# Rotary queries in a recurrent transformer kernel: the half exchange moves from DMA to VectorE, with two result slots

### Which function is being tuned?

```python
q = _rmsnorm(x @ wq_a.T, q_a_ln_w) @ wq_b.T          # [8, 256, 32 heads, 64 plain + 64 rotary]
q_nope, q_pe = (q[..., :NOPE], q[..., NOPE:])
...
q_pe = _apply_rope(_deinterleave(q_pe), cos[None, :, None, :], sin[None, :, None, :])
...
# _apply_rope(x) = x * cos + _rotate_half(x) * sin;  _rotate_half swaps the halves, one with a minus
scores = jnp.einsum('bqhd,bkhd->bhqk', q_full, k_full) * softmax_scale     # causal, softmax, times v, wo
x = x + s * g                                                             # s: attention, g: gate
```

### Which lines change?

- `take_rope` writes the sine product straight to the other 64 partitions: instead of one product of 128 x 512 into `s.w`, two of 64 x 512, each read from one half and written to the other. `s.swap`, `swap_halves` and its semaphores go; `add_turned` waits for `roped` and adds `s.w`.
- `s.u` gets two slots per parity (`u % 2`), with a semaphore for each; `take_rope` waits for the stores of the unit before last and for the addition of the unit before (`q_added`).
- First stage: ACT issues the latent piece's stores; SP's load of the output weights moves behind the gate store of the odd tile; the rotary stores of a unit are issued in its own tile's round.
- Attention: the pieces move from `m % 4` = 0, 2, 3 to `m % 8` = 0, 1, 2 (first unit) and 3, 5, 6 (second), table `PIECE`; so `take_rope` moves from every even step to steps 0, 1, 3, 5 of 8, `add_turned` to 1, 2, 4, 6, the stores to 2, 3, 5, 7. ACT copies the latent piece between its second and third exponential of `m % 4 == 2`.
- The zeros are no longer two transfers from ACT at the start, but 26 of 768 KB from SP, one per step from entry 6 on.

```diff
+PIECE = {0: 0, 1: 1, 2: 2, 3: 0, 5: 1, 6: 2}
 def query_slots(s):
-    s.u, s.w, s.swap = (s.carve(2, 4 * P) for _ in range(3))
+    s.u = s.carve(2, 2, 4 * P)
+    s.w = s.carve(2, 4 * P)
     s.lat = s.carve(4 * P)
...
+    if not (isinstance(unit, int) and unit < 2):
+        dve.wait_ge(s.u_kept[par][i], (unit - i) * 32)
     if not (isinstance(unit, int) and unit == 0):
-        dve.wait_ge(s.u_kept[par], unit * 64)
+        dve.wait_ge(s.q_added, unit * 2 + (par - 1))
...
     v.tensor_tensor(u, q, over_e(s.tables_t[:, 0]), ALU.mult)
-    v.tensor_tensor(w, q, over_e(s.tables_t[:, 1]), ALU.mult).then_inc(s.roped, 1)
-def swap_halves(sp, s, unit, par):
-    sp.wait_ge(s.roped, unit * 2 + par + 1)
     for to, of in ((slice(0, P // 2), slice(P // 2, P)), (slice(P // 2, P), slice(0, P // 2))):
-        sp.dma_start(s.swap[to, par], s.w[of, par]).then_inc(s.swapped[par], 16)
+        last = v.tensor_tensor(w[to], q[of], over_e(s.tables_t[of, 1]), ALU.mult)
+    last.then_inc(s.roped, 1)
-def add_turned(pool, s, unit, par):
-    pool.wait_ge(s.swapped[par], unit * 32 + 32)
-    s.nc.gpsimd.tensor_tensor(s.u[:, par], s.u[:, par], s.swap[:, par], ALU.add).then_inc(s.q_added, 1)
+def add_turned(pool, s, unit, i, par):
+    pool.wait_ge(s.roped, unit * 2 + par + 1)
+    u = s.u[:, par, i]
+    s.nc.gpsimd.tensor_tensor(u, u, s.w[:, par], ALU.add).then_inc(s.q_added, 1)
...
     # first stage, SP, tiles 2i and 2i + 1
-                if i + 1 < NB:
-                    sp.wait_ge(foldo, i + 1)
-                    bring_wo(2 * i + 2)
-                    bring_wo(2 * i + 3)
                 for t in (2 * i, 2 * i + 1):
                     keep_gate(t)
-                    if t > UNITS_FROM:
...
+                    if t % 2 and i + 1 < NB:
+                        sp.wait_ge(foldo, i + 1)
+                        bring_wo(2 * i + 2)
+                        bring_wo(2 * i + 3)
                     if UNITS_FROM <= t < NT - 1:
-                        swap_halves(sp, s, t - UNITS_FROM, 0)
-                        swap_halves(sp, s, t - UNITS_FROM, 1)
+                        u = t - UNITS_FROM
+                        keep_rope_piece(sp, s, 0, u, 0, u)
+                        keep_rope_piece(sp, s, 0, u, 1, u)
...
     # attention, PE and DVE
-            if making(b) and m % 4 != 1:
+            if making(b) and m % 8 in PIECE:
                 w.piece(b, m, pair, e, first)
...
-            if making(b) and m % 2 == 0:
-                take_rope(dve, s, unit_of(b, m), m // 2 % 2, psum(6))
+            if making(b) and PIECE.get(m % 8, 2) < 2:
+                take_rope(dve, s, unit_of(b, m), of_entry(m) % 2, PIECE[m % 8], psum(6))
...
     # attention, SP and ACT
+    def blank_rows(sp, i):
+        n = NBLK // 3
...
+            sp.dma_start(rows[:, at:at + 3], zeros.unsqueeze(1).broadcast_to([P, 3, D])).then_inc(s.blank, 16)
...
-            act.wait_ge(s.zeros_ready, 1)
-            for rows in (s.xs, s.ys):
-                act.dma_start(rows.rearrange("(n p) h -> p n h", p=P),
-                              zeros.unsqueeze(1).broadcast_to([P, NBLK, D])).then_inc(s.blank, 16)
```

More of the change, by code:

```diff
@@ L165, in build @@
             "pieces_made", "rope_taken", "latent_piece_out", "q_added", "latent_piece_kept"))
[L166 to L167 removed]
+        s.u_kept = [[s.sem(f"rope_piece{par}_kept{i}") for i in range(2)] for par in range(2)]
         with ExitStack() as scope:
@@ L590, in _ @@
                     for par in range(2):
-                        take_rope(dve, s, t - UNITS_FROM, par, psum(par))
+                        take_rope(dve, s, t - UNITS_FROM, t % 2, par, psum(par))
             fold_rest(NB - 1)
@@ L753, in to_queries, with keep_rope_piece @@
     return s.queries[ds(pair, 1), :, u, row:row + 32, head].rearrange("o t r n -> (o r) t n")
-def keep_rope_piece(sp, s, pair, u, par):
+def keep_rope_piece(sp, s, pair, u, par, unit):
+    sp.wait_ge(s.q_added, unit * 2 + par + 1)
     for half in range(2):
@@ L842, in piece @@
                 pe.wait_ge(s.roped, unit * 2 + 2)
-            elif m in (6, 14) and not (first and m == 6):
-                pe.wait_ge(proj_used, b * 2 + (0 if m == 6 else 1))
+            elif m % 8 == 5 and not (first and m == 5):
+                pe.wait_ge(proj_used, b * 2 + (0 if m == 5 else 1))
             else:
                 pe.wait_ge(s.roped, unit * 2 + 1)
-            make_piece(pe, s, pair + 1, 4 * e + m // 4, part, psum(6))
+            make_piece(pe, s, pair + 1, 4 * e + of_entry(m), part, psum(6))
         def score(self, b, m, n):
@@ L1051, in act_step @@
             for hh in range(4):
+                if hh == 2 and making(b) and m % 4 == 2:
+                    latent_piece_leaves(act, s, unit_of(b, m), psum(6))
                 last = sc.activation(Pr[:, m % 4, hh, 0:w], scores_bank(m)[:, w * hh:w * hh + w], ACT.Exp,
@@ L1054, in act_step @@
             last.then_inc(expd, 1)
-            if making(b) and m % 4 == 3:
-                latent_piece_leaves(act, s, unit_of(b, m), psum(6))
         three = behind(3)
@@ L1090, in sp_step @@
                 bring_queries(sp, b + 1, ahead - 16, pair + e, 1 - e, b * 16 + m)
-        if making(b) and m % 2 == 0:
-            swap_halves(sp, s, unit_of(b, m), m // 2 % 2)
-        if making(b) and m % 4 == 2:
-            sp.wait_ge(s.q_added, unit_of(b, m) * 2 + 1)
-            keep_rope_piece(sp, s, pair + 1, 4 * e + m // 4, 0)
-        if m % 4 == 0 and (making(b) if m else making(b - 1)):
-            to, u = (pair + 1, 4 * e + m // 4 - 1) if m else (pair + e, 3 if e else 7)
-            sp.wait_ge(s.q_added, unit_of(b, m) * 2)
-            keep_rope_piece(sp, s, to, u, 1)
-            sp.wait_ge(s.l_out, unit_of(b, m))
-            keep_latent_piece(sp, s, to, u)
+        if making(b) and m % 8 in (2, 3, 5, 7):
+            of = m - m % 8 + (0 if m % 8 < 5 else 3)
+            par = 0 if m % 8 in (2, 5) else 1
+            keep_rope_piece(sp, s, pair + 1, 4 * e + of_entry(of), par, unit_of(b, of))
+            if par:
+                keep_latent_piece(sp, s, pair + 1, 4 * e + of_entry(of), unit_of(b, of))
+        if not making(b):
+            blank_rows(sp, (b - (NB - 2)) * 16 + m)
         if m == 6 and not first:
@@ L1115, in bring_queries @@
             sp.nop(nofuse=True)
-            for kept in (*s.u_kept, s.l_kept):
-                sp.wait_ge(kept, b * 256 + 64 * (m + 1))
+            sp.wait_ge(s.l_kept, b * 256 + 64 * (m + 1))
+            for kept in s.u_kept:
+                sp.nop(nofuse=True)
+                sp.wait_ge(kept[m % 2], b * 128 + 64 * (m // 2 + 1))
         sp.dma_start(QT[0:KC, m % QT_RING], s.queries[ds(pair, 1), 2 * e + m // 8, m % 8].rearrange(
             "o r h n -> (o r) h n")).then_inc(q_in[m % QT_RING], 16)
+    def blank_rows(sp, i):
+        n = NBLK // 3
+        if i == 0:
+            sp.wait_ge(s.zeros_ready, 1)
+        if i < 2 * n:
+            rows = (s.xs, s.ys)[i // n].rearrange("(n p) h -> p n h", p=P)
+            at = 3 * (i % n)
+            sp.dma_start(rows[:, at:at + 3], zeros.unsqueeze(1).broadcast_to([P, 3, D])).then_inc(s.blank, 16)
     def load(sp, t, par):
@@ L1153, in _ @@
         def _(dve):
-            take_rope(dve, s, 7, 0, psum(7))
-            take_rope(dve, s, 7, 1, psum(5))
+            take_rope(dve, s, 7, 1, 0, psum(7))
+            take_rope(dve, s, 7, 1, 1, psum(5))
             whole(dve, dve_step)
```

57 lines of the change are left out of this document (27 added, 30 removed).

### Where does the old version spend its time?

How to read it: one execution, slowest core, us unless ns; L and a number is a source line. 1 busy time by engine, 2 the same in 40 slices (tenths; PEclk the granted TensorE clock), 3 DMA queues, 4 the chain that set the end, 5 groups by cost and what they waited for, 6 DMA issues and landing times. The chain is left out here.

```text
span 1514.7 us, 24232 instructions
## 1 busy us (share of the span) xinstructions
PE 1322.6 (87%) x7286; PEld 1094.0 (72%) x7287; DVE 657.7 (43%) x1367; ACT 506.9 (33%) x1655; POOL 602.6 (40%) x463
## 2 busy tenths in 40 slices
PE   6987652589999988899997787999999999999996
PEld 6933321467767766677775586999999999999993
DVE  5362221266666656665674671222222222222227
ACT  3431110245555454555653541212211111122114
POOL 0020120244545444453442645525347071653343
PEclk9898775699999999999998898999999999999999
DMA  9034569955565545554220658636458283763458
GB/s 286 8 96 130 142 165 311 358 141 133 140 156 128 143 114 146 129 146 108 86 72 12 235 182 290 197 139 200 170 166 286 78 279 105 237 226 109 132 171 301
DMA packets 155768, 252.08 MB, mean 166 GB/s; under 512 B 16896, under 2 KB 74640, under 8 KB 155360
## 3 DMA queue, kind: packets, MB, share of 16 engines
q1 hardware_dynamic: 114992, 123.35, 29.4%
q0 software_dynamic: 25056, 96.99, 19.0%
q10 hardware_dynamic: 15632, 30.67, 5.7%
HBM read 153.17 MB, written 81.00 MB: 155 GB/s over the span
## 5 line engine op out<-in xcount | busy, mean ns | idle before, releaser
L1993 PE MATMUL bank<-expert_weights,rows_t 128*128 x1872 | 360.8, 348 | 5.4 <-issue 2.4
L1993 PEld LDWEIGHTS bank<-expert_weights,rows_t 128*128 128x128 f32 x1872 | 342.2, 190 | 9.7 <-issue 6.7
L1075 POOL TENSOR_TENSOR room<-room 128x1024 f32<-128x1024 f32 (+1 forms) x128 | 187.7, 1466 | 244.8 <-DVE room L977 244.6
L1052 ACT ACTIVATE room<-bank,room 128x256 f32<-128x256 f32 (+1 forms) x512 | 208.5, 421 | 160.3 <-DVE room L1000 160.2
L864 PE MATMUL bank<-room 96*128 (+2 forms) x1024 | 194.0, 333 | 10.7 <-DMA room<-turned_queries 10.4
L864 PEld LDWEIGHTS bank<-room 96*128 96x128 f32 x1024 | 163.2, 196 | 27.8 <-DMA room<-turned_queries 14.3
L1220 POOL TENSOR_TENSOR expert_weights<-x_keep,expert_weights 128x1600 fp32r<-128x1600 f32 (+2 forms) x49 | 159.9, 3265 | 51.9 <-DMA expert_weights<-w 51.5
L1915 DVE TENSOR_TENSOR x_keep<-x_keep,bank 128x400 f32<-128x400 f32 x78 | 44.5, 571 | 306.3 <-ACT x_keep L1835 304.9
L2016 PE MATMUL bank<-expert_weights,act_t 128*128 x702 | 165.7, 389 | 1.9 <-ACT act_t L1840 1.0
L742 POOL TENSOR_TENSOR room<-room 128x512 f32<-128x512 f32 x64 | 81.5, 1274 | 206.6 <-DMA room<-room 206.2
L2016 PEld LDWEIGHTS bank<-expert_weights,act_t 128*128 128x128 f32 x702 | 131.5, 188 | 26.8 <-issue 2.4
(11 more groups left out here) (257 smaller groups left out, 1613.2 us busy)
## 6 DMA issues: line engine op xcount, KB each, us to landing
expert_weights<-w POOLq DMA_DIRECT2D x31, 800.0 KB, 6.9
turned_queries<-room SPq DMA_DIRECT2D x384, 64.0 KB, 1.8
room<-turned_queries SPq DMA_DIRECT2D x128, 192.0 KB, 2.6
x_keep<-w POOLq DMA_DIRECT2D x28, 800.0 KB, 5.3
room<-room SPq DMA_DIRECT2D x128, 128.0 KB, 2.4
x_keep<-w POOLq DMA_DIRECT2D x14, 768.0 KB, 5.6
expert_weights<-w POOLq DMA_DIRECT2D x14, 768.0 KB, 7.1
rows_by_expert<-room ACTq DMA_DIRECT2D x1, 9984.0 KB, 35.6
```

Of the source, the lines that this page charges most:

```text
L1052: last = sc.activation(Pr[:, m % 4, hh, 0:w], scores_bank(m)[:, w * hh:w * hh + w], ACT.Exp, bias=nb[:, par, hh:hh + 1], accum_out=sm[:, p ...
L1075: g.tensor_tensor(pr, pr, rs[:, one[1] % 2].unsqueeze(2).broadcast_to([P, 4, w]), ALU.mult).then_inc(normed, 1)
L1993: last = mm(psum(2 * hf + w)[:, 0:HF], xgT[:, par, of_x, P * k:P * k + P], W[:, ds(off + (of_w * SLOT + (k * 2 + w) * FF + hf * HF), HF)], ...
```

### How long did it take before?

| | |
|---|---|
| three runs | 1512.29, 1512.78, 1513.21 us; median 1512.78 |
| the profiled execution | 1516.6 us, span 1514.7 us (1.9 us lie around the span) |
| PE busy | 1322.6 us, 87% of the span |
| DVE, POOL, ACT busy | 657.7, 602.6, 506.9 us |
| mean granted clock of PE | 0.946 of full |

### What did the forecast say?

The prediction took the loop as bound by PE and the two stretches ahead of it as not. Terms -44 - 46 + 9 + 1 = -80 gave span 1434.7, execution 1436.6, median 1433 us; range 1410 to 1462.

### What happened to the run time?

Change in run time: -4.6%.

| | before | after |
|---|---|---|
| median | 1512.64 us (four runs, 1512.29 to 1513.21) | 1443.55 us (four runs, 1440.79 to 1444.74) |
| ratio | | 0.954, 95% interval 0.9524 to 0.9557 |
| profiled execution, span | 1516.6, 1514.7 us | 1443.91, 1442.1 us |
| PE busy; mean granted clock | 1322.6 us; 0.946 | 1307.5 us; 0.970 |

The account below looks back on a forecast made before the run.

Parts of the forecast that it names:

- A: First stage: block ends near 186 us instead of 231, with 1 us given back for DMA; -44 us.
- B: Start of attention: first marker 16 us into the block instead of 40.8, next 65.8 later instead of 87.0; -46 us.
- C: Attention loop, five entries: new stalls for the probability copy less waits that go; +9 us, bounds -14 and +25.
- held starts: In the loop: three starts that change halves taken at 0.72 us each; without that rule about 11 us less.
- D: Zeros written in entries 6 and 7 as 26 transfers, DMA share about 0.8; +1 us, bounds 0 and 10.
- The transfers do not set the tile: First stage, rival: transfers keep PE waiting at 9.0 us a tile, 15 us lost, 1448 us; chance 0.08.
- the zeros do not reach PE: Entries 6 and 7, rival: each zero transfer delays the query load behind it, 1455 us; chance 0.06.
- the chain opens: First stage, rival: stores of the unit before last land too late, the stage's gain is lost, 1477 us; chance 0.03.
- No new stall: Loop, rival: DVE may catch up, so the loop gives -14 us, 1410 us; chance 0.10.
- Rival 5: Steps 2, 4, 6 of entries 0 to 5: clock falls after waits, 1522 us, decides from 14 us an entry; chance 0.03.

### Why was the prediction right or wrong?

**A was right in size, and partly for another reason.** The stage ends 1.4 us earlier than forecast, and the 1 us given back to the transfers was not needed. But the prediction named the slot first. Taken back one at a time, the slot gives up 3.1 us, and an exchange in SP's queue, ahead of its own stores, 25.4; the remaining part of the 46 (latent stores to ACT, the weight load's place, the order of the stores) was not taken apart, and what it rests on stays open.

**B was right in size**: 16.25 and 64.8 us against 16 and 65.8, and 40.6 of the 46.8 follow the zeros. The second number was helped by luck: it was taken as the loop's entry, 71.5, less a projection, and that entry came at 74.1.

**C failed in what the new stalls would be set against, and in putting the slower clock behind them at nothing.** The forecast was 7.5 us of stalls per entry, less 2.8 for the projection, less another 2.8 of waits that the stalls would swallow, at no cost in clock: +1.9 per entry. Over five entries:

| part | forecast | measured |
|---|---|---|
| stalls for the copy | +37.5 | +40.4 |
| projection's wait | -14 | -14 (no row left) |
| other waits swallowed | -14 | -7.9 (idle 29.5 less 14.0 is 15.5; 48.0 less 40.4 is 7.6) |
| longer PE busy time | 0 | +4.4 (322.7 - 318.3) |
| sum | +9.5 | +22.9 |

The stalls were priced to within 8%, at the right lines and steps (in entry 2, steps 2, 4 and 6: 1.83, 2.16 and 1.73 us against 1.8, 1.9 and 1.6), and the held starts at 0.72 were right (0.70). What failed is "I take 1.9, since an engine that PE waits for catches up meanwhile": the other waits shrank by 7.9 us instead of 14, and PE's busy time, left as it was, rose by 4.4. It rose in the groups behind these waits: the matmuls of the projections take 64.1 us instead of 60.5, of the transposes 74.5 instead of 72.1, of the values 32.0 instead of 29.9 (they overlap in part, so the busy time rises by less). Of the 13.4 us that the table is off, 6.1 are the first, 4.4 the second and 2.9 the stalls themselves. The upper end of that very sentence, 4.7 per entry, is near what came (4.6), but by luck: it has neither the swallowed waits (1.6 per entry) nor the longer busy time (0.9). So the entries took 74.1 us on average, not 71 to 72, just short of the 75 that the prediction named as a sign of being wrong. The held starts, too, cost more than the 11 us set on them: without them the loop is 21.3 us shorter. Of these, 10.6 are the waits that the 11 stood for; the other 10.5, longer busy time, were not priced.

**D was right**: entry 6 takes 56.19 us at a DMA share of 0.87, and 56.23 us in the run with the zeros at the start.

**The rivals.** The transfers do not set the tile, although DMA stands at 0.80, the zeros do not reach PE, and the chain opens: `take_rope` waits for no store in the first stage. "No new stall" did not come. Rival 5's mechanism did, but at 0.9 us per entry of busy time over before (4.4 / 5), or 2.9 over the loop with one product ((322.7 - 308.3) / 5), far from the 14 at which it decides. After all five waits for the copy of 2.05 to 2.16 us, and after three of the eight of 1.72 to 1.83, matmuls ran at the lower level; it is a part of an entry that slows, the granted clock of the loop staying at 0.96. The section of the Trainium skill on short, frequent idling between groups of matmuls ("TensorE: Matmul & The Clock Gate", "A second HAM failure mode: psum-queue depth-cycling") has the clock swing between its two levels, and these rows agree.

In the sum the span came out 7.4 us above the forecast of 1434.7: C +13.9, A -2.4, B -0.8, D -1.0, the rest -2.3. The median came 10.5 above 1433, since the 3.8 us taken off for the profiled execution of before have no counterpart after: there the profiled execution is 0.4 above the median.

### What carries over to other kernels?

The same edit earned 25 us in one stage, against an exchange queued ahead of its own stores, and cost 38 in the next: replace a transfer by engine work where the transfer's round trip is on the path (a queue that stands for it), and leave it where steps of slack hide it, even if that keeps two forms of one helper. When operations move ahead of something that the bound engine needs soon, take a discount for swallowed waits only where a row shows which wait goes (14 us were taken here out of the idle time as a whole, 7.9 came), and add the slower matmuls behind the longest of them (4.4 us here). And moving the late operation within a busy engine's step moves much of the wait: another order won 18.6 us of the loop, a shorter step 41.4.

### What did the runs show of the hardware?

- A VectorE operation of 128x512 starts 0.60 us after one of its kind when both begin at the same partition, and 0.69 to 0.71, after the end of the other, when they do not; it is the change that costs, not reading one half and writing the other, so two half products in place have two held starts and the crossed ones three.
- Those 0.32 us per `take_rope` cost the loop 21.3 us over some 38 of them, 0.56 each: PE's wait and then matmuls at the lower level, such as a projection of 6.96 instead of 5.71 us after a wait of 2.16.
- The issue of one transfer of 9984 KB held ScalarE's queue for 25.31 us when another of the same size had just been issued; cut into 26 on SP's queue, the same zeros cost entry 6, in which 16 of them are issued, no time (56.19 us, 56.23 without them).
